# Gate and up projections of a sparse MLP by one level of Strassen's algorithm, in a six-layer float32 decoder kernel

## The edit

The token tile and the chunk of features are each cut in two (2 tiles by 2 halves of 512 features), as are the weights (2 column blocks of 344 by 2 halves), and the gate and up products of each such square are made with 7 products in place of 8 (Strassen's algorithm in Winograd's form). The sums of the activations are made by GpSimd in the MLP; the sums of the weights (4 blocks for each square) are made by GpSimd in the LoRA mixture, one square per step, and stored to HBM. VectorE adds the products up from PSUM, 7 additions for each square; ScalarE copies the first product out, and applies SiLU to the sums in SBUF. GpSimd now does the multiplication of gate and up. The ring has 8 buffers of 704,512 bytes, one for each product. The up product of the first pair runs right behind the gate product of the second, into the tile that later holds the transposed values, without waiting for the thresholds; the multiplication follows when they are there. The placement of the 32 counts and of the transposes changes with it.

```diff
+        blocks = sb("blocks", [P, 2, 2, HALF_K])
+        sums = sb("sums", [P, 4, HALF_K])
...
+                    if not is_first(it):
+                        sp.wait_ge(sums_made, it)
+                    for n in range(2):
+                        sp.dma_start(blocks[:, n, :, :],
+                                     rows(w_gu, it, n).rearrange("p (k n) -> p k n", k=2)).then_inc(blocks_full, 16)
...
+                    sp.wait_ge(sums_made, it + 1)
+                    sp.dma_start(w_sums[bass.ds(it * (4 * P), 4 * P), :].rearrange("(t p) n -> p t n", p=P),
+                                 sums[:, :, :]).then_inc(sums_stored, 16)
...
+                    b11, b21 = blocks[:, 0, 0, :], blocks[:, 0, 1, :]
+                    b12, b22 = blocks[:, 1, 0, :], blocks[:, 1, 1, :]
+                    t1, t2, t3, t4 = (sums[:, t, :] for t in range(4))
+                    pool.wait_ge(blocks_full, 32 * (it + 1))
+                    if not is_first(it):
+                        pool.wait_ge(sums_stored, 16 * it)
+                    nc.gpsimd.tensor_tensor(t1, b12, b11, ALU.subtract)
+                    nc.gpsimd.tensor_tensor(t3, b22, b12, ALU.subtract)
+                    pool.drain()
+                    nc.gpsimd.tensor_tensor(t2, b22, t1, ALU.subtract)
+                    pool.drain()
+                    nc.gpsimd.tensor_tensor(t4, b21, t2, ALU.subtract).then_inc(sums_made, 1)
+                    if more:
+                        norm.pool(pool, it + 1)
...
-RING = 4
+STEPS = BLOCKS_I // 2
+HC = DC // 2
 PIECES = 2 * BLOCKS_I
-DOWN = [(2 * g, 2) for g in range(10)] + [(20, 1), (21, 1)]
-assert BLOCKS_I % RING == 0 and len(DOWN) % RING == 0
...
+A11, A12, A22, S3, S1, S2, S4 = range(7)
+A21 = S3
+P1, P2, P6, P7, P5, P4, P3 = range(7)
+PRODUCTS = [(A11, ("block", 0, 0)), (A12, ("block", 0, 1)), (S2, ("sum", 1)), (S3, ("sum", 2)), (S1, ("sum", 0)),
+            (A22, ("sum", 3)), (S4, ("block", 1, 1))]
+NP = len(PRODUCTS)
+LOADS_W = NP * STEPS
+DOWN = [(c, 0, D) for c in range(20)] + [(c, h * BANK, BANK) for c in (20, 21) for h in range(2)]
+RING = 8
+LOADS = 2 * LOADS_W + len(DOWN)
+T_U2, T_11, T_U3, T_22, T_V, T_21, T_12 = range(1, 8)
+NT = 7
+TAKEN_AT = {P6: T_U2, P7: T_U3, P5: T_V, P2: T_11, P4: T_21, P3: T_12}
...
+TURN_IN_UP = {1: (0, 1), 2: (2, 3), 3: (4, 5, 6, 7)}
+TURN_AT_DOWN = 5
+X_AT_DOWN = 13
...
+COUNTS_EARLY = 28
+COUNTS_BEHIND_FIRST = 17
+COUNTS_IN_UP = 3
...
+                def weights(m, i, slot):
+
+                    q, (_, source) = i // NP, PRODUCTS[i % NP]
+                    if source[0] == "block":
+                        row, half = (m * BLOCKS_I + 2 * q + source[1]) * P, source[2]
+                        src = w_gu[row:row + P, half * HC * WIDE:(half + 1) * HC * WIDE]
+                    else:
+                        row = ((m * STEPS + q) * 4 + source[1]) * P
+                        src = w_sums[row:row + P, :]
...
+                def x_sums(j, half):
+
+                    a = [xT[:, half, n, :, :] for n in range(NP)]
+                    pool.wait_ge(xT_ready, 4 * (j + 1))
+                    nc.gpsimd.tensor_tensor(a[S1], a[A21], a[A22], ALU.add)
+                    pool.drain()
+                    nc.gpsimd.tensor_tensor(a[S3], a[A11], a[A21], ALU.subtract)
+                    nc.gpsimd.tensor_tensor(a[S2], a[S1], a[A11], ALU.subtract)
+                    pool.drain()
+                    nc.gpsimd.tensor_tensor(a[S4], a[A12], a[S2], ALU.subtract)
+                    pool.drain().then_inc(xs_ready, 1)
+
+                def weigh(j, half, q):
+
+                    for at, p, b, up in ((T_11, 0, 2 * q, u1), (T_22, 1, 2 * q + 1, t22), (T_21, 1, 2 * q, u3),
+                                         (T_12, 0, 2 * q + 1, u2)):
+                        part = part_of(half, p, b)
+                        pool.wait_ge(up_taken, NT * STEPS * j + (NT * q + at))
+                        nc.gpsimd.tensor_tensor(part, part, up[:, q % 2, :], ALU.mult).then_inc(h_ready, 1)
+
...
+                def threshold():
                     nc.vector.tensor_copy(thr[:, :, 0], trial)
                     v.drain()
...
+                def sizes(half, p):
+                    nc.vector.tensor_scalar(magnitude.bitcast(U32), s[:, 2 * half + p, :].bitcast(U32), 0x7fffffff,
+                                            None, ALU.bitwise_and)
+                    v.drain()
+
+                def keep(half, p):
+                    part = s[:, 2 * half + p, :]
+                    nc.vector.scalar_tensor_tensor(part, magnitude, thr[:, p, :].bitcast(F32), part, ALU.is_ge, ALU.mult)
+                    v.drain()
...
+                def combine(j, q, k, out, sums, full, taken):
+
+                    v.wait_ge(full, LOADS_W * j + (NP * q + k + 1))
+                    nc.vector.tensor_tensor(out, sums, PS[:, bank_of(q, k), 0:WIDE], ALU.add).then_inc(taken, 1)
...
+                def step(j, q, outs, copied, full, taken, between):
+
+                    first_sums(j, q, copied, full, taken)
+                    output_11(j, q, outs[0], full, taken)
+                    between(0)
+                    next_sums(j, q, outs[1], full, taken)
+                    between(1)
+                    output_21(j, q, outs[2], full, taken)
+                    between(2)
+                    output_12(j, q, outs[3], full, taken)
...
+                def first_up_step(q, between):
+                    outs = [first_up[:, p, b * WIDE:(b + 1) * WIDE]
+                            for p, b in ((0, 2 * q), (1, 2 * q + 1), (1, 2 * q), (0, 2 * q + 1))]
+                    step(0, q, outs, up_first, up_full, up_taken, between)
...
+                    if first:
+                        for q in range(STEPS):
+                            gate_step(1, 1, q, lambda at: some(1))
+                        for q in range(STEPS):
+                            first_up_step(q, lambda at: some(1))
+                    elif second:
+                        for q in range(STEPS):
+                            gate_step(j + 1, 1 - half, q, lambda at: some(1))
+                    elif left:
+                        some(1)
+                        gate_step(j + 1, 1 - half, 0, lambda at: some(1))
+                        some(COUNTS)
+                        threshold()
+                        apply = [lambda: sizes(half, 0), lambda: keep(half, 0), lambda: sizes(half, 1), lambda: keep(half, 1)]
+                        gate_step(j + 1, 1 - half, 1, lambda at: apply.pop(0)())
+                        gate_step(j + 1, 1 - half, 2, lambda at: apply.pop(0)() if apply else None)
+                        add(j - 1)
+                        gate_step(j + 1, 1 - half, 3, lambda at: None)
+                    if first or second:
+                        some(COUNTS)
+                        threshold()
+                        for p in range(2):
+                            sizes(half, p)
+                            keep(half, p)
+                    if first:
+                        for p in range(2):
+                            part = s[:, 2 * half + p, :]
+                            nc.vector.tensor_tensor(part, part, first_up[:, p, 0:I], ALU.mult)
+                        v.drain().then_inc(h_ready, 4 * STEPS)
+                    if second:
+                        add(j - 1)
...
+                    if not first:
+                        for q in range(STEPS):
+                            weighed(j, q)
+                            if not left and q == 0:
+                                threshold()
+                                sizes(half, 0)
+                                keep(half, 0)
+                                sizes(half, 1)
+                                up_step(j, q, lambda at: keep(half, 1) if at == 0 else None)
+                                add(j - 1)
+                            else:
+                                up_step(j, q, lambda at: some_next(1))
+                    some_next(1)
...
+                def up_p1(j, q):
+                    if q >= 2 and not is_first(j):
+                        act.wait_ge(h_ready, 4 * STEPS * j + 4 * (q - 1))
+                    act.wait_ge(up_full, LOADS_W * j + (NP * q + P1 + 1))
+                    nc.scalar.activation(u1[:, q % 2, :], PS[:, bank_of(q, P1), 0:WIDE], ACT.Copy).then_inc(up_first, 1)
...
+                def silu(j, half, q):
+                    for taken, p, b in ((T_11, 0, 2 * q), (T_22, 1, 2 * q + 1), (T_21, 1, 2 * q), (T_12, 0, 2 * q + 1)):
+                        part = part_of(half, p, b)
+                        act.wait_ge(gate_taken, NT * STEPS * j + (NT * q + taken))
+                        nc.scalar.activation(part, part, ACT.Silu).then_inc(gate_silu, 1)
...
+                def product(half, q, k, load, full):
+                    bank, (a, _) = bank_of(q, k), PRODUCTS[k]
+                    slot, use = load
+                    pe.wait_ge(ring_full[slot], 16 * use)
+                    for c in range(HC):
```

(120 more changed lines are left out.)

311 lines of the change are left out of this document (153 added, 158 removed).

## The computation

```python
x = x + self_attention(layernorm(x))
x = x + window_attention(layernorm(x), ctx)
x = x + lora_mixture(layernorm(x))      # 64 experts of rank 16, best 16 by router
# the sparse MLP, I = 2752, per token:
n = layernorm(x)
s = silu(n @ w_gate.T)                  # 2752 values
s[the 1376 smallest |s|] = 0            # exact top half by magnitude
x = x + (s * (n @ w_up.T)) @ w_down.T
x = x + autocorrelation_attention(layernorm(x), ctx)
x = x + routed_linear(layernorm(x))
```

## The kernel as it stood

| what | before |
|---|---|
| time, three runs | 4765.2, 4775.07, 4778.28 us |
| profiled execution | 4773.62 us |
| its span | 4771.8 us |
| granted TensorE clock, mean | 0.971 of full speed |
| busy: TensorE, VectorE, ScalarE, GpSimd | 4384.1, 2508.8, 1804.5, 110.2 us |
| moved by DMA | 492.86 MB |

### Profiler output for the unedited kernel

How to read it: one execution, slowest core, us unless ns; L and a number is a source line. 1 busy time by engine, 2 the same in 40 slices (tenths; PEclk the granted TensorE clock), 3 DMA queues, 4 the chain that set the end, 5 groups by cost and what they waited for, 6 DMA issues and landing times. The chain is left out here.

```text
span 4771.8 us, 59023 instructions
## 1 busy us (share of the span) xinstructions
PE 4384.1 (92%) x19986; PEld 2471.9 (52%) x19986; DVE 2508.8 (53%) x5785; ACT 1804.5 (38%) x3443; POOL 110.2 (2%) x158
## 2 busy tenths in 40 slices
PE   8999997988887999895999999999999997998898
PEld 4555554666653444363565656565656553444444
DVE  4455554666551221128948484848484805887222
ACT  2333342555550000027737363737373602332000
POOL 0000000000000000000000000000000000000111
PEclk9999998999998999997999999999999998999999
DMA  3011001111113111142343445353544443443321
GB/s 129 27 40 36 30 31 48 46 57 56 51 41 117 47 45 53 59 162 102 112 176 140 176 140 189 136 187 137 183 140 164 151 149 114 146 146 105 115 79 66
DMA packets 111786, 492.86 MB, mean 103 GB/s; under 512 B 12369, under 2 KB 14290, under 8 KB 95186
## 3 DMA queue, kind: packets, MB, share of 16 engines
q1 hardware_dynamic: 111570, 489.97, 29.1%
HBM read 414.43 MB, written 50.33 MB: 97 GB/s over the span
## 5 line engine op out<-in xcount | busy, mean ns | idle before, releaser
L1803 PE MATMUL g_ps<-g_ring,g_xT 128*128 128x344 f32 x2048 | 601.4, 454 | 66.2 <-DVE g_s L1615 66.2
L1819 PE MATMUL g_ps<-g_ring,g_sT 128*128 128x512 f32 (+1 forms) x1408 | 610.0, 593 | 0.6
L1763 PE MATMUL g_ps<-g_ring,g_xT 128*128 128x344 f32 x2048 | 597.3, 454 | 9.2 <-DMA g_ring<-in_w_gate 8.5
L1803 PEld LDWEIGHTS g_ps<-g_ring,g_xT 128*128 128x128 f32 x2048 | 387.7, 191 | 264.8 <-issue 69.2
L1763 PEld LDWEIGHTS g_ps<-g_ring,g_xT 128*128 128x128 f32 x2048 | 390.0, 191 | 217.1 <-issue 15.9
L1681 ACT ACTIVATE g_spare_act<-g_high,g_small 128x1504 bf16<-128x1504 uint16 x256 | 394.1, 1540 | 206.1 <-DVE g_small L1581 123.3
L1681 ACT ACTIVATE g_spare_act<-g_low,g_small 128x1504 bf16<-128x1504 uint16 x256 | 394.3, 1541 | 118.8 <-DVE g_small L1581 104.8
L1819 PEld LDWEIGHTS g_ps<-g_ring,g_sT 128*128 128x128 f32 (+1 forms) x1408 | 265.6, 190 | 332.2 <-issue 330.6
L1554 DVE TENSOR_SCALAR_CACHE_REDUCE g_spare<-g_low,g_small 128x1248 uint16<-128x1248 uint16 x256 | 376.9, 1510 | 17.4 <-issue 4.6
L1554 DVE TENSOR_SCALAR_CACHE_REDUCE g_spare<-g_high,g_small 128x1248 uint16<-128x1248 uint16 x256 | 376.7, 1509 | 9.1 <-issue 1.1
L593 PE MATMUL a_ps<-a_wqkv,a_xT 128*128 128x512 f32 x768 | 339.3, 595 | 0.0
(11 more groups left out here) (232 smaller groups left out, 5363.9 us busy)
## 6 DMA issues: line engine op xcount, KB each, us to landing
g_ring<-in_w_gate SPq DMA_DIRECT2D x64, 1376.0 KB, 6.1
g_ring<-in_w_up SPq DMA_DIRECT2D x64, 1376.0 KB, 5.8
g_ring<-in_w_down SPq DMA_DIRECT2D x80, 1024.0 KB, 4.8
c_vf<-c_vf SPq DMA_DIRECT2D x64, 256.0 KB, 3.8
a_xn<-in_x SPq DMA_DIRECT2D x16, 512.0 KB, 3.9
a_xr<-in_x SPq DMA_DIRECT2D x16, 512.0 KB, 3.5
x<-a_xr SPq DMA_DIRECT2D x16, 512.0 KB, 2.9
w_xn<-x SPq DMA_DIRECT2D x16, 512.0 KB, 3.9
```

Source lines behind the costliest of these rows:

```text
L1763: last = nc.tensor.matmul(PS[:, 4 + n % 4, 0:WIDE], xT[:, 2 * half + p, c, :], ring[:, b % RING, c * WIDE:(c + 1) * WIDE], start=(c == 0), ...
L1803: last = nc.tensor.matmul(PS[:, 4 + n % 4, 0:WIDE], xT[:, 2 * half + p, c, :], ring[:, b % RING, c * WIDE:(c + 1) * WIDE], start=(c == 0), ...
L1819: last = nc.tensor.matmul(PS[:, 2 * p + h, :], sT[0:q, p, c, :], ring[0:q, g % RING, col:col + BANK], start=(c == 0), stop=(c == len(IC) - 1))
```

## Timing with the edit

The edit saved 1.5% of the run time.

The changed kernel takes 4699.68 us in the median of four runs (4697.9 to 4712.11), against 4776.67 us (4765.2 to 4784.99) for the kernel before in runs beside them. The ratio is 0.9849, with a 95% interval of 0.9825 to 0.9873: 61 to 84 us less.

A forecast was written before the change was run, and what follows sets the result against it. TensorE was taken to bound the kernel in the sparse MLP. From 4775 us, less 150 (products) and 15 (first pair), plus 20 (second pair), 15 (stalls) and 8 (store), came about 4653 us, range 4610 to 4710 us.

The forecast's parts named there:

- The 150 us for the products: Sparse MLP, gate and up on TensorE: one product in eight removed, (601.4 + 597.3) / 8 = 150 us less.
- 15 us off in all for the first pair: First pair: gate-weight wait vanishes and up product fills idle time, though the search ends some 50 us later; 15 us less.
- about 20 us lost in the second pair: Second pair: 15 remaining counts (59 us), additions and thresholding outlast its neighbour's 65 us gate product by about 20 us.
- 15 us of stalls: Up product, three counts to a step: VectorE and TensorE run nearly level, so 15 us of stalls allowed.
- the wait of 8.5 us for gate weights: Start of the sparse MLP: this wait should vanish, as part of the 15 us taken off.
- the mixture's store: End of the LoRA mixture: last store of weight sums, 2.8 MB, comes behind its last step, adding about 8 us.
- the VectorE load: Per pair: 56 additions replace 16 multiplications; VectorE needs about 185 us of about 215 us, staying off the path.
- The other side, a weight stream too slow: Gate and up weights: stream held to 189 GB/s, kernel ends near 5270 us; chance of slower by over 0.3%: 0.07.

## Afterwards

### Why the prediction was right, and where its terms were too small

Forecast was a gain, 4653 us with 4610 to 4710 us as the range; measured were 4699.68 us. The direction and the range held, but only 10 us inside the range's upper end: 77 us gained where 122 were forecast. The 150 us for the products were right as the cause. Three other terms missed, all in the same direction: 15 us gained in the first pair, 20 us lost in the second, and 15 us of stalls.

**The main cause, forecast as such and shown.** TensorE bounds the sparse MLP, and the change takes one in eight of its gate and up products away, 150 us of its 1198.7. In the middle of the MLP, where TensorE waits for next to nothing, a pair went from 231.4 to 213.7 us, 17.6 us less where the products' share is 18.7. With the search for the thresholds shortened to 17 of 32 counts, and the VectorE work placed where TensorE doesn't wait for it, the changed kernel took 4606.8 us and the kernel before, shortened alike, 4718.6 us: 112 us, with pairs of 213 us in place of 231. By the two traces, what is missing of the 150 us even so went in the first pair (19), in the last one (8), between them (3) and ahead of the MLP (9). With the full search the change gained 77 us, since 72 us of the 150 were given back in the MLP and 8 us ahead of it; the 7 us between the 70 that this leaves and the 77 measured are of the size in which the other layers differ from one execution to the next (5 us between the two profiled, up to 14 us ahead of the MLP over all that were).

**The step "15 us off in all for the first pair" was mis-sized: it measured 2.6 us.** The idle for the first thresholds was to shrink from 66 to about 50 us, and did, to 52.4 us. But the wait of 8.5 us for gate weights, which was to vanish, was still 7.5 us, and three costs were new: a wait of 5.65 us while VectorE makes the low keys (6.1 us), the transposes and the first copy behind the search, 7.2 us where transposes between up products had cost 3.5 us, and some 2 us more of restarts at a lower clock. The search also began late: VectorE had its keys at 2103.3 us and then stood 16.2 us, as the addition of the second pair's first gate products comes ahead of the first count in its program, and these products waited for that weight load. With three counts put ahead of them, the idle fell to 40.8 us and this part of the MLP by 13.3 us. The reorder is worth much: with the first pair's up product put back behind the thresholds, this part of the MLP took 36.6 us more and was longer than before the change, though it has 28 us less of products. The kernel took 4748.9 us, 0.9948 of before; 12.7 us of that arose ahead of the MLP, in code that was not touched, and why is open.

**The step "about 20 us lost in the second pair" was mis-sized: it measured 44 us.** I counted 15 counts behind a gate product and assumed that the 17 ahead of them fit under the first pair's down product. They did not: ScalarE has all twelve copies of transposed values ahead of its first count, and VectorE waited 27.6 us for that. With five counts put ahead of the four late copies, the pair took 238.5 us in place of 256.6, and the kernel 4681.5 us. What was left were waits of 8.2 and 12.3 us, during which the trace has VectorE at counts, thresholding and keys in one piece between gate and up. They went only when the second pair was treated like the later ones and the search shortened as well, so the share of each is not shown.

**The step "15 us of stalls" was half of what came: 30 us.** The five turns in the middle, from the gate product of the fourth pair to the up product of the last, gave back 11.5 us, near the forecast. Up and down product of the last pair gave back 18.8 us, which was not in the sum on its own. The last pair's thresholding stands right ahead of its up product (waits of 2.7 and 5.3 us), and SyncE, whose one program does loads and stores in order, stood 27.4 us at the store of the pair before and issued no weight load from 3721 to 3748 us, so that TensorE then waited 5.15 us for one. The rest of the 18.8, 5.6 us, is the lower clock behind these waits.

**Missing in the sum: TensorE's clock at a restart.** The forecast took the products left at the speed of before, and they were busy 15 us longer than that; these 15 us are part of the 2.6, 44 and 30 us above, not a further loss. Windows of the changed kernel around one restart show why (length; busy time and number of records of PE, PEld, DVE, ACT, POOL; PEclk, DMA share, GB/s):

```profile
2405.00:2415.00 10.00, 0.00 (x0) 0.00 (x0) 8.91 (x15) 6.80 (x9) 0.00 (x0) 0.50 0.00 0
2415.00:2425.00 10.00, 9.98 (x29) 6.44 (x30) 9.22 (x21) 6.34 (x8) 0.00 (x0) 0.83 0.46 140
2425.00:2440.00 15.00, 15.00 (x54) 9.84 (x53) 13.04 (x29) 11.49 (x17) 0.00 (x0) 1.00 0.91 296
```

After 16 us without work the clock is at half, its level of 1.2 GHz, and 10 us later full again, 2.4 GHz; the first ten microseconds hold 29 records where full clock, at 69.67 us for 240, holds 34. The 256 gate records around this wait took 76.3 us, without the wait itself; with five counts moved ahead on ScalarE, and no such wait, the same records took 74.3 us. So this stall cost itself and 2 us more. The products' records were busy 1064.0 us in the changed kernel and 1050.6 us in the one with the shortened search and no stalls between its products; 1.8 us of the 13.4 lie in the first gate product, ahead of any of these stalls. The price is not the same each time: behind the same wait of 2.73 us in the last pair, eight records took 2.58 us in the changed kernel, at full clock, and 4.27 us with the five counts moved, at 0.60 of it. By the Trainium skill, page "TensorE: Matmul & The Clock Gate", section "HAM oscillation — how this bites in real kernels", waits that recur between groups of matmuls make the engine restart slowly each time; the trace agrees, with some 12 us lost at the waits of 16.2, 8.2, 12.7, 3.6, 2.7 and 5.3 us that the other run did not have.

**Right: the mixture's store and the VectorE load.** About 8 us were forecast for the store of the last weight sums, and the gap to the MLP's first product grew by 8.0 us, with SyncE waiting 6.7 us for that store to land. VectorE was forecast to stay off the path in the later pairs, needing 185 us of 215; a pair took 214 us, with VectorE busy for 164 of them.

**The other side, a weight stream too slow, did not come.** Windows of the changed kernel, a steady pair and part of its up product:

```profile
2646.00:2860.00 214.00, 213.31 (x686) 124.78 (x686) 164.35 (x339) 121.49 (x170) 20.78 (x22) 1.00 0.76 253
2720.00:2780.00 60.00, 59.98 (x228) 40.14 (x227) 49.63 (x114) 37.91 (x52) 12.53 (x15) 1.00 0.85 287
```

The fear was that the stream could hold no more than the 189 GB/s of the busiest long stretch before, where the products, 704,512 bytes for every 2.33 us, want 302 GB/s. The queues moved 253 GB/s over a pair and 287 GB/s in the product phase, and TensorE waited for no load in these pairs. The 189 GB/s of the kernel before was its demand and not a limit. By the Trainium skill, page "SBUF — State Buffer", section "SBUF: two separate sides", DMA and the engines reach SBUF through ports that can't contend; the trace agrees, with VectorE's counts at 1509 ns beside a stream of 253 GB/s and 1510 ns before, beside 160 GB/s.

### What to carry to other kernels

When work is taken from the engine that bounds a steady loop, price the first and the last turns of the loop on their own: here the five turns in the middle gave 82 of 94 us, while the second and the last pair grew longer than before. For each helper engine write down its program order around these turns, and ask what the first instruction of a serial search, or the load behind a store, has to stand behind; a count that is ready waits for every copy ahead of it. Measure such a change once more with the helpers' work shortened in both kernels, but keep the long single instructions where they were, or the shortened run brings a stall of its own.

### What the runs showed of the hardware that was not expected

Even a short gap can lower the clock: in the changed kernel with a shortened search, behind an idle of 2.76 us, 24 records took 8.75 us, where the 56 records that start at 2584.67 us of the same run, without a gap, took 16.46 us, 7.05 us for 24. The granted clock there (columns as in the windows above):

```profile
2603.00:2606.00 3.00, 2.11 (x4) 1.40 (x5) 2.63 (x5) 2.85 (x3) 0.00 (x0) 0.61 0.47 187
2606.00:2609.00 3.00, 3.00 (x9) 1.84 (x9) 2.57 (x9) 0.89 (x3) 0.00 (x0) 0.83 0.05 4
2609.00:2612.00 3.00, 3.00 (x12) 2.00 (x11) 3.00 (x6) 2.84 (x5) 0.00 (x0) 1.00 0.91 259
```

It need not: in the changed kernel itself the eight records behind an idle of 2.73 us ran at full clock, and those behind the next one, of 5.29 us, began at half. Idle times of 0.97 us had no such cost: the 240 records behind one took 69.67 us, as did those behind an idle of 0.33 us. GpSimd's multiplication of 344 columns took 0.92 to 0.95 us, nearly twice VectorE's 0.51 us for an addition of as many, and was nowhere what TensorE waited for in the changed kernel.
